# Attention with experts on eight cores: expert weights loaded one by one inside attention, output rows' loads reordered

### What does this kernel compute?

```python
x = L0_attn_x                                  # (4, 4096, 1024)
xn = _layernorm(x, axis=-1)
# attention, 16 heads of 64:
q = split(xn @ Wq.T + bq); k = split(xn @ Wk.T + bk); v = split(xn @ Wv.T + bv)
q = _apply_rope(_rmsnorm(q, norm_w), cos, sin)
k = _apply_rope(_rmsnorm(k, norm_w), cos, sin)
pattern = jnp.square(einsum('bqhd,bkhd->bhqk', q, k) / 64) * causal
s = xn + einsum('bhqk,bkhd->bqhd', pattern, v).reshape(B, S, D) @ Wo.T
# mixture of 8 experts, the best 2 of each row:
logits = xn @ gate_w.T + gate_b                # all but the top 2 set to -inf
expert_out = einsum('bsd,edo->bseo', xn, expert_w) + expert_b
g = _silu(einsum('bseo,bse->bso', expert_out, softmax(logits)))
out = x + s * g
```

### What was edited?

Seven of the eight expert loads leave the first stage. Attention's loop issues one at each of the pairs b = 4, 14, 24, 34, 44, 54 and 64; expert 2 stays where it was. The chunks stand in pairs 84 to 290 instead of 60 to 316. The gathers of the experts' results begin four pairs after the last chunk, one output tile per pair. In the last stage the finished row is written in `y2` in place of `xc`, so that the load of a later row of x needs no finished store; the load of z for tile rc + 2 is issued as soon as the product of tile rc is done, ahead of the store of the tile before.

```diff
-CH_FROM, CH_TO = 60, 316
+CH_FROM, CH_TO = 84, 290
...
+        def load_zrc(E, rc):
+            E.dma_start(
+                out=zrc[rc % 2].rearrange("p (c r) -> p c r", c=C2),
+                in_=zsp_d[:, :, rc * 128:(rc + 1) * 128].rearrange(
+                    "c p r -> p c r")).then_inc(s_zr[rc % 2], 16)
+
+        def load_xc(E, rc):
+            E.dma_start(out=xc[rc % 3], in_=x_d[rc * 128:(rc + 1) * 128, :]
+                        ).then_inc(s_xc[rc % 3], 16)
...
-            for rc in range(RCO):
-                E.dma_start(
-                    out=zrc[rc % 2].rearrange("p (c r) -> p c r", c=C2),
-                    in_=zsp_d[:, :, rc * 128:(rc + 1) * 128].rearrange(
-                        "c p r -> p c r")).then_inc(s_zr[rc % 2], 16)
-                if rc == 0:
-                    for r in range(3):
-                        E.dma_start(out=xc[r],
-                                    in_=x_d[r * 128:(r + 1) * 128, :]
-                                    ).then_inc(s_xc[r], 16)
+            for rc in range(2):
+                load_zrc(E, rc)
+            for rc in range(3):
+                load_xc(E, rc)
+            for rc in range(RCO + 1):
+                if rc + 2 < RCO:
+                    E.wait_ge(s_o, rc + 1)
+                    load_zrc(E, rc + 2)
                 if rc >= 1:
                     m = rc - 1
                     E.wait_ge(s_fin, m + 1)
                     E.dma_start(out=out_d[m * 128:(m + 1) * 128, :],
-                                in_=xc[m % 3]).then_inc(s_out[m % 3], 16)
-                if rc >= 2 and rc + 1 < RCO:
-                    r = rc + 1
-                    E.wait_ge(s_out[r % 3], 16 * (r // 3))
-                    E.dma_start(out=xc[r % 3],
-                                in_=x_d[r * 128:(r + 1) * 128, :]
-                                ).then_inc(s_xc[r % 3], 16)
-                if rc + 2 < RCO:
-                    E.wait_ge(s_o, rc + 1)
-            m = RCO - 1
-            E.wait_ge(s_fin, m + 1)
-            E.dma_start(out=out_d[m * 128:(m + 1) * 128, :], in_=xc[m % 3]
-                        ).then_inc(s_out[m % 3], 16)
+                                in_=y2[m]).then_inc(s_out[m % 3], 16)
+                    if m + 3 < RCO:
+                        load_xc(E, m + 3)
...
-                if tiles[n] == (NG - 2, "V", 1):
-                    E.wait_ge(s_xn, RC)
-                    cast_expert(E, 4)
-                    cast_expert(E, 5)
-                if tiles[n] == (NG - 1, "V", 0):
-                    E.wait_ge(s_pj, 2 * last_k + 2)
-                    cast_expert(E, 0)
-                    E.wait_ge(s_rot, 4 * NKQ)
-                    cast_expert(E, 6)
-                    E.wait_ge(s_add, 2 * NKQ)
-                    cast_expert(E, 7)
+
             E.wait_ge(s_pj, 2 * NT)
-            cast_expert(E, 1)
-            cast_expert(E, 3)
+            E.wait_ge(s_rot, 4 * NKQ)
+            E.wait_ge(s_add, 2 * NKQ)
...
+            cast_at = {4 + 10 * i: e
+                       for i, e in enumerate((0, 1, 3, 4, 5, 6, 7))}
+            first_y = group_of[NCH - 1] + 4
...
+                if b in cast_at:
+                    cast_expert(E, cast_at[b])
+
...
-                if b == min(group_of[NCH - 1] + 4, len(chunk_at) - 1):
+                if b == first_y:
                     E.wait_ge(s_mh, 2 * NTILE)
                     for i in range(2):
                         E.wait_ge(s_yo[i], 16 * NTILE)
-                    for rc in range(RCO):
-                        for j, to in ((rc, y1[rc]), (RCO + rc, y2[rc])):
-                            E.indirect_dma_start(
-                                out=to, out_offset=None, in_=y_d[:, :],
-                                in_offset=bass.IndirectOffsetOnAxis(
-                                    ap=idx[:, j:j + 1], axis=0)
-                            ).then_inc(s_yg[rc // 4], 16)
+                if first_y <= b < first_y + RCO:
+                    rc = b - first_y
+                    for j, to in ((rc, y1[rc]), (RCO + rc, y2[rc])):
+                        E.indirect_dma_start(
+                            out=to, out_offset=None, in_=y_d[:, :],
+                            in_offset=bass.IndirectOffsetOnAxis(
+                                ap=idx[:, j:j + 1], axis=0)
+                        ).then_inc(s_yg[rc // 4], 16)
...
-                E.tensor_tensor(xc[rc % 3], y2[rc], xc[rc % 3], ALU.add
+                E.tensor_tensor(y2[rc], y2[rc], xc[rc % 3], ALU.add
                                 ).then_inc(s_fin, 1)
```

### What does the profiler show before the change?

One profiled execution on the slowest core, in us unless ns is written; L12 is line 12 of the kernel. 1 busy time (PEld: TensorE's weight loads), 2 busy tenths in 40 slices (PEclk: granted clock), 3 DMA queues, 4 the chain that ended last, 5 costly groups with the idle time before them and its releaser, 6 DMA issues.

```text
span 1399.0 us, 21928 instructions; the slowest of 8 cores (1390.5 to 1399.0 us)
## 1 busy us (share of the span) xinstructions
PE 981.9 (70%) x5701; PEld 378.5 (27%) x5784; DVE 727.3 (52%) x1018; ACT 608.2 (43%) x740; POOL 551.2 (39%) x576
## 2 busy tenths in 40 slices
PE   0379999999692008888888988888888884144553
PEld 0134444444340002233223232222322321011211
DVE  0266676587541007886656665666666562124332
ACT  0444464455330006775655655655555552211211
POOL 2044554556882203333324242242422324624344
PEclk9989999999896557999999999999999997578677
DMA  9934354276469894143426243252422615944333
GB/s 192 219 110 144 115 167 152 92 197 135 90 92 173 167 192 102 48 105 102 113 74 165 70 129 99 72 156 69 137 89 81 140 52 163 329 164 120 113 115 103
DMA packets 131374, 179.90 MB, mean 129 GB/s; under 512 B 65976, under 2 KB 86584, under 8 KB 128960
## 3 DMA queue, kind: packets, MB, share of 16 engines
q1 hardware_dynamic: 116784, 126.28, 31.7%
q0 software_dynamic: 14480, 52.22, 17.5%
HBM read 145.30 MB, written 58.36 MB: 146 GB/s over the span
## 4 chain that ended last, share of the span: by engine, by line
PE 45%; issue 10%; DMA 10%; DVE 10%; ACT 9%; POOL 7%; SPq 6%; another core or an unknown queue 2%; ACTq 0%; DVEq 0%; POOLq 0%
PE pbt L725 12%; PE p L564 8%; ACT s_sb L905 7%; PE p L677 7%; PE p L698 6%; PE p L607 5%; SPq L439 4%; DMA s_sb<-zsp 4%; DVE s_sb L1179 4%; PE p L817 3%; DMA s_sb<-vsp 3%; DMA s_gb_bc<-gb 2%; DVE s_we L1015 2%; POOL s_sb L1406 1%
## 5 line engine op out<-in xcount | busy, mean ns | idle before, releaser
L905 ACT ACTIVATE s_sb<-p 128x1024 bf16<-128x1024 f32 (+3 forms) x418 | 365.3, 926 | 253.7 <-PE p L677 250.1
L1406 POOL TENSOR_TENSOR s_sb<-s_sb,s_masks 128x256 bf16<-128x256 bf16 x256 | 172.2, 694 | 438.3 <-ACT s_sb L905 305.6
L1179 DVE CAST s_sb<-p 128x1024 bf16<-128x1024 f32 (+3 forms) x222 | 220.3, 993 | 174.4 <-PE p L677 171.7
L677 PE MATMUL p<-s_sb 64*128 64x512 bf16 (+3 forms) x1280 | 205.1, 359 | 147.4 <-DMA s_sb<-vsp 94.1
L698 PE MATMUL p<-s_sb 128*64 128x512 bf16 (+3 forms) x1280 | 191.5, 368 | 18.1 <-POOL s_sb L1406 11.3
L725 PE MATMUL pbt<-s_we,s_sb 128*128 x584 | 183.0, 380 | 18.5 <-issue 12.3
L564 PE MATMUL p<-s_we 128*128 128x512 bf16 x747 | 178.7, 392 | 9.6 <-DVE s_sb L1039 7.2
L817 PE MATMUL p<-s_sb 128*128 128x512 bf16 x250 | 82.7, 499 | 123.2 <-DMA s_sb<-zsp 118.1
L1183 DVE TENSOR_TENSOR s_sb<-s_sb 128x1024 bf16<-128x1024 bf16 (+3 forms) x222 | 146.2, 659 | 23.5 <-DVE s_sb L1179 0.5
L677 PEld LDWEIGHTS p<-s_sb 64*128 64x128 bf16 x1280 | 57.4, 94 | 278.7 <-issue 270.6
L607 PE MATMUL p<-s_we 128*128 128x512 bf16 x496 | 120.4, 398 | 9.0 <-DVE s_we L1015 7.7
(11 more groups left out here) (107 smaller groups left out, 874.8 us busy)
## 6 DMA issues: line engine op xcount, KB each, us to landing
yrows<-s_sb SPq DMA_DIRECT2D x78, 256.0 KB, 2.1
s_we<-x SPq DMA_DIRECT2D x32, 512.0 KB, 7.0
s_we<-we POOLq DMA_DIRECT2D x8, 2048.0 KB, 24.9
s_we<-rope SPq DMA_DIRECT2D x8, 1024.0 KB, 6.7
ksp<-s_sb SPq DMA_DIRECT2D x32, 256.0 KB
vsp<-s_sb SPq DMA_DIRECT2D x32, 256.0 KB
s_sb<-ksp SPq DMA_DIRECT2D x8, 1024.0 KB
s_sb<-vsp SPq DMA_DIRECT2D x8, 1024.0 KB
```

The costliest lines, as they stand in the source:

```text
L677: mm = E.matmul(ptri[i % 3][:, u * 512 + off:(u + 1) * 512], kTw[w % 2][64 * u:64 * u + 64, kb * 128:(kb + 1) * 128], qT[n % 4][64 * u:64 ...
L905: E.activation(both_heads(pat[i % 6], off), both_heads(ptri[i % 3][:, :], off), AF.Square).then_inc(s_act, 1)
L1179: E.tensor_copy(P, both_heads(ptri[i % 3][:, :], off)).then_inc(s_cpy, 1)
L1406: E.tensor_tensor(B, B, masks[:, mask * 128:(mask + 1) * 128] .rearrange("p q -> p () q").broadcast_to([128, 2, 128]), ALU.mult).then_inc( ...
```

### What were the times without the change?

| what | value |
|---|---|
| time, median of 3 runs | 1407.29 us (1401.22 to 1407.72) |
| profiled execution: time, span | 1400.84 us, 1399.0 us |
| busy: TensorE, VectorE, ScalarE, GpSimd | 981.9, 727.3, 608.2, 551.2 us |
| granted clock of TensorE, mean of the core | 0.893 |
| first product of attention begins | 521.78 us |
| TensorE busy, 460 to 500 us | 0.00 us, DMA share 0.87 |
| TensorE busy, 800 to 900 us | 86.31 us, DMA share 0.34 |
| TensorE busy, 1300 to 1350 us | 26.26 us, DMA share 0.39 |

### Did it help?

Run time went down by 8.5%.

The changed kernel takes 1285.52 us (median of four runs, 1283.09 to 1288.94) against 1407.51 us for the kernel before on the same chip (median of four): a ratio of 0.9149, interval 0.9109 to 0.9188, 122 us less. The slowest core of the profiled execution spans 1287.3 us, the median core of either die about 1272.

What follows compares the result with a forecast made beforehand. It took waits on DMA before attention and in the tail as what the change acts on, with attention's work unchanged: 1407 - 62 - 115 + 15 = 1245 us; predicted 1243, 8 in 10 between 1205 and 1290.

Steps and rivals of the forecast that it cites:

- the two places of the gain: Ahead of attention, about 62 us from an earlier start; in the tail after attention, 115 us.
- One term: Attention itself: keeps its work at about 640 us, with 15 us added for shared DMA engines and GpSimd's gathers.
- The start of attention: Ahead of attention: with only expert 2 loaded there, start near 460 us instead of 521.6, about 62 us gained.
- The load of k and v: Between projections ending near 430 us and attention's start: an estimated 22 us, after a few us for the last stores.
- The last stage: Tail after attention: about 230 us falls to about 115, sixteen tiles at 6 us plus 20 us around them.
- 21.5 / 4 = 5.4 us per tile: Last stage: 21.5 us between z loads of every second tile, now spread over four tiles by the later wait.
- The finished row two tiles back: Last stage before the change: a z load is queued behind a finished row two tiles earlier, two tiles per 21.5 us.
- The completed store: Last stage before the change: the finished row two tiles earlier is itself queued behind a completed store.
- The row four tiles back: Last stage after the change: z loads wait for the row four tiles back, 5.4 us per tile.
- the rounding from 5.4 to 6: Last stage: pace per tile raised from 5.4 to 6 us for DMA and GpSimd limits.
- Attention itself: Attention's step pairs: about 640 us as now, plus 15 us for DMA sharing at the start and gathers between masks.
- The rival for a slower kernel: Attention's start: seven expert loads at 41.0 us each, 287 us, stall chunks 165 us; about 1410 us; slower: chance 0.01.

### Why was the prediction right in sum and wrong in one term?

The forecast was 1243 us (its sum gives 1245), between 1205 and 1290; the kernel took 1285.5, a ratio of 0.9149 to the kernel before (0.9109 to 0.9188). The direction and the two places of the gain were right. One term was mis-sized by 55 us, and a start that came 16 us sooner than forecast made up for part of it; that the sum stayed inside the range, near its upper end, is in part luck.

**Main cause.** Three parts of the change gain, each measured by undoing it alone in the changed kernel: the new order of loads in the last stage is worth 69 us (ratio 0.9641 without it), the expert loads moved behind attention's start 32 us (0.9377), the gathers moved among the last pairs 21 us (0.9296). Together they are 122 us, about the whole gain. The 32 us are what is left of a far larger one: on a middle core (core 7, as below where no other is named) attention starts 78 us sooner, and about half of that is lost again in its first pairs.

**The start of attention: forecast a gain of 62 us, measured 78.** The first product with v came at 446.5 us, against 524.9 before. The forecast had attention wait for stores and for v because the expert loads were on the way. That was right: with the loads put back alone, attention started at 530.0 us. The load of k and v was guessed at 22 us; the first load of v was issued at 430.6 us, and the first scores began at 443.5, 12.9 us later.

**The last stage: forecast 230 to 115 us, measured 227 to 116.** The size was right, the mechanism in part. The forecast was that a load of z is queued behind the row finished two tiles earlier, and that behind a completed store; in the changed kernel it would wait for the row four tiles back, 21.5 / 4 = 5.4 us per tile, 6 with other limits. The store queue of the kernel before and, in the last three rows, that of the changed kernel (start us, us):

```profile
1258.50 0.34 SPq L519 DMA_DIRECT2D out<-s_sb  x1
1258.92 0.38 SPq L524 DMA_DIRECT2D s_sb<-x  x1
1262.09 0.37 SPq L507 DMA_DIRECT2D s_sb<-zsp  x1
1271.56 0.34 SPq L519 DMA_DIRECT2D out<-s_sb  x1
1271.99 0.38 SPq L524 DMA_DIRECT2D s_sb<-x  x1
1272.47 0.74 SPq L507 DMA_DIRECT2D s_sb<-zsp  x1
```

```profile
1187.12 0.34 SPq L527 DMA_DIRECT2D out<-s_we  x1
1187.50 0.42 SPq L409 DMA_DIRECT2D s_sb<-x  x1
1188.02 0.74 SPq L403 DMA_DIRECT2D s_sb<-zsp  x1
```

- The finished row two tiles back was a wait at work: seven of the last twelve z loads of the kernel before go out 0.9 us after the store of such a row, as at 1272.47. The other five, as at 1262.09, go out when the product of the tile just ahead has ended (here at 1262.0), 2.4 to 4.0 us after the store. The forecast missed this second wait, with which load and product take turns though there are two buffers. Both were taken away together, and no run shows what either is worth alone.
- The completed store was no wait: the load of x goes out 0.4 us after the start of a store. With the old order of loads and no wait for the store the products with Wo still took 166 us, against 171 with it and 92 in the changed kernel; on core 2 it was 164 against 161.
- The row four tiles back is what a z load now waits for, as forecast: ten of the last twelve go out 0.9 us after a row's store. But another engine sets the pace, as the chain of waits of the changed kernel shows:

```profile
1181.41 2.36 POOL s_we L1431
1183.90 2.12 POOL s_we L1434
1186.08 0.93 issue
1187.01 2.37 POOL s_we L1431
```

GpSimd's product and sum of a row follow one another without a gap (the 0.93 us lie inside the sum, which runs for 3.15 us), 5.6 us from row to row; it is busy for 84.56 of 115 us. The forecast left GpSimd to the rounding from 5.4 to 6. That 21.5 / 4 gave nearly the same number was luck.

**Attention itself: forecast 15 us longer, measured 70.** This is the step that failed. The forecast named both mechanisms, "experts and key loads share the DMA engines at the start, and GpSimd issues gathers between masks near the end", and gave them 15 us together, without a row behind the number.
- The first 84 pairs took 168 us and not the 122 that follow from 1.45 us a pair, which is 46 us more. With the seven expert loads left out they took 126.7 us, TensorE's waits for z in them fell from 45.7 to 6.6 us, and the kernel ran 36 us faster (0.8891, 0.8755 to 0.9027). So the expert loads are the cause. While one was on the way, a 1 MB load of v took up to 38.0 us, where 12.9 is the most without; the next issue of the store queue stood for up to 31 us, and z waited for its norms. With the loads' order changed instead, norms ahead of keys and values, the gain was 5 us, inside the intervals: a store of z was then held behind the load of v for 46.36 us, and the next norms' load behind the store. The DMA share was 0.99 from 529 to 561 us:

```profile
529.00:561.00 32.00, 11.36 (x80) 4.10 (x78) 11.72 (x15) 12.01 (x14) 7.89 (x13) 0.76 0.99 198
```

- The Trainium skill, "DMA: Bandwidth & Descriptors", section "Queues, rings and completion order", says that each DMA engine takes turns between the queues that have work for it. The trace agrees as far as it shows it: with expert loads in GpSimd's queue the v load of the other queue took 38.0 us at most, with none 12.9. The turns themselves no run here shows.
- The last 30 pairs took 65.6 us, where 30 times 1.45 is 43.5: 22 us more. With all gathers issued behind attention the same stretch took 44 us on core 2, and TensorE waited 3.0 us for masks in it, where it had waited 21.9. But the last stage then took 155 us on that core and not 115, so the early gathers pay for themselves.

**The rival for a slower kernel**, expert loads that land at 41.0 us each and stop the first chunk, did not come: they landed in 13.9 to 20.7 us. It was attention's own loads that were slowed beside them.

### What carries over to other kernels?

A load taken off a stage's head is not free in the stage that it is moved into: compare its DMA time with what that stage's own loads leave over, and look for the smallest load that stands in the same queue as a large one. Two buffers do not overlap a load with work if the issuing loop waits for the newest work before the next load. When a loop holds a load behind two waits, read in the queue's timeline which of them ends last at each turn: here each ended last at some of the tiles, on core 7 at most 4 us after the other, so that taking away one alone would gain little (an estimate from these rows; no run did it). A term for contention needs a row of its own, here the landing times of attention's loads with and without expert loads beside them.

### What was not expected of the hardware?

An issue on the store queue is not always short. On core 7 of the changed kernel the same instruction (L382) took a median of 0.57 us and up to 31 us when a load of v, in pieces of 256 bytes, stood ahead of it and the DMA share was 0.99. The issuing engine stands for all that time, and everything behind it in program order.

Operations of VectorE and GpSimd that overlap in the last stage grew longer. VectorE and GpSimd in the changed kernel, core 7 (start us, us, engine, line):

```profile
1181.64 3.19 DVE L1274 SCALAR_TENSOR_TENSOR s_we<-s_we,s_g 128x1024 f32<-128x1024 f32 x1
```

```profile
1181.41 2.35 POOL L1431 TENSOR_TENSOR s_we<-s_we 128x1024 f32<-128x1024 f32 x1
1183.90 3.15 POOL L1434 TENSOR_TENSOR s_we<-s_we,s_sb 128x1024 f32<-128x1024 f32 x1
```

VectorE's sum takes 1.28 us in the kernel before and 3.19 here: it starts inside GpSimd's product and ends 1.07 us after that has ended, at 1184.83. GpSimd's sum takes 2.35 us elsewhere and 3.15 here: it ends 2.22 us after VectorE's. One seems to wait for the other in turn, which makes the 4.7 us of GpSimd's two operations 5.5 per tile. The Trainium skill, "SBUF — State Buffer", section "Who interferes with whom", says that a VectorE instruction with two SBUF inputs contends with a GpSimd instruction that reads SBUF. The trace agrees: in the run with the old order and no wait for the store, where the two do not overlap, they take 1.28 and 2.34 us; and VectorE's sum of the next row (L1270), whose second tensor lies in PSUM, takes 1.26 us beside GpSimd's sum (from 1185.89 us). No run here changed this alone.
